# One round trip through DRAM for the softmax denominators of four token blocks, in place of one for each block

### What is the reference?

```python
h = _layernorm(x, axis=-1) * (1 + ca) + sa          # x: (4, 2048, 256), 16 heads of 16
qkv = einsum('bsm,qhdm->qbhsd', h, W_qkv)
attn = softmax(where(causal_mask, -1e30, Q @ K.T) * dk ** -0.5)
ctx = einsum('bhqk,bhkd->bhqd', attn, V)
x = x + ga * (concat(ctx) @ W_o.T)
h = _layernorm(x, axis=-1) * (1 + cb) + sb
probs = sigmoid(h @ router_w.T)                      # 8 experts, the best 2 weighted to sum 1
y_e = square(relu(h @ w1[e])) @ w2[e]                # widths 256 (4 experts) and 512 (4)
x = x + gb * sum(combine[:, e] * y_e)
```

### What does the change do?

`inverses_of` now serves a whole batch: it waits until all four groups of the batch have stored all their contexts and denominators, loads the denominators of four blocks at once (`sums` is four times as wide), and stores their inverses at once. It is called ahead of `fetch` of the first block of each batch, and it itself waits for its store; the waits of `fetch` for inverses and context stores are gone. VectorE inverts once in a batch, at chunk 32 (before: 64) of the stream in which the batch's first block is used (before: in the stream ahead of the one that uses a block).

```diff
--- before.py
+++ after.py
@@ -126,7 +126,7 @@
 
 HIDDEN_BLOCKS = NBLK - BPB
 WIDEN, MOD, GATE_INVERSE, FIRST_PLACES = 20, (30, 34, 38, 42), (60, 80, 100, 120), 140
-INVERT, CONTEXT, PROJECT, RESIDUAL, STATISTICS, DEVIATION = 64, 50, (56, 60), (66, 70), 75, 79
+INVERT, CONTEXT, PROJECT, RESIDUAL, STATISTICS, DEVIATION = 32, 50, (56, 60), (66, 70), 75, 79
 CENTRE, MODULATE, TRANSPOSE, ROUTE, PROBABILITY, RANK = 84, 90, (97, 101), 110, 120, 123
 SHARE, COUNT, OVER = 126, 136, 146
 SCORES_TO = {c: HG * (n // POINTS) + (1, 2, 2, 3, 4)[n % POINTS] for n, cs in enumerate(PLAN) for c in cs}
@@ -725,7 +725,7 @@
         empty_id = sb("empty_id", [P, TT], I32)
 
         work = [sb(f"work{k}", [P, KK * TB]) for k in range(4)]
-        sums = sb("sums", [P, H * TB // P])
+        sums = sb("sums", [P, BPB * H * TB // P])
         num, den, h2t = (w[:, :].rearrange("p (k t) -> p k t", k=KK) for w in work[0:3])
         centred, over, gated, xres = (w[:, :].rearrange("p (t d) -> p t d", t=TT) for w in work)
         row = sb("row", [P, TT, ROW])
@@ -874,16 +874,17 @@
                 for k in range(2):
                     pool.wait_ge(empty_out[k], 16 * ((FILLS + 1 - k) // 2) + 16 * TT * (1 - k))
 
-                def inverses_of(n):
-                    g, j = BPB * (n // BPB + 1) - 1, n % BPB
-                    pool.wait_ge(ctx_stored[j % 2], 32 * (2 * g + j // 2 + 1))
-                    if n:
-                        pool.wait_ge(inverse_out, 16 * n)
-                    nc.gpsimd.dma_start(sums[:, :], dens[n].rearrange("h (c t) -> (h c) t", t=H * TB // P)
-                                        ).then_inc(sums_in, 16)
-                    pool.wait_ge(inverted, n + 1)
-                    nc.gpsimd.dma_start(inverses[n].rearrange("h (c t) -> (h c) t", t=H * TB // P), sums[:, :]
-                                        ).then_inc(inverse_out, 16)
+                def inverses_of(b):
+                    for k in range(2):
+                        pool.wait_ge(ctx_stored[k], 64 * (NG // B) * (b + 1))
+                    if b:
+                        pool.wait_ge(inverse_out, 16 * b)
+                    nc.gpsimd.dma_start(sums[:, :], dens[b * BPB:(b + 1) * BPB].rearrange(
+                        "n h (c t) -> (n h c) t", t=BPB * H * TB // P)).then_inc(sums_in, 16)
+                    pool.wait_ge(inverted, b + 1)
+                    nc.gpsimd.dma_start(inverses[b * BPB:(b + 1) * BPB].rearrange(
+                        "n h (c t) -> (n h c) t", t=BPB * H * TB // P), sums[:, :]).then_inc(inverse_out, 16)
+                    pool.wait_ge(inverse_out, 16 * (b + 1))
 
                 def fetch(n):
                     cols = slice(n * TB, (n + 1) * TB)
@@ -892,9 +893,6 @@
                         pool.wait_ge(over_out, 16 * n)
                     else:
                         pool.wait_ge(mod_steps, 2 + B)
-                    pool.wait_ge(inverse_out, 16 * (n + 1))
-                    g, j = BPB * (n // BPB + 1) - 1, n % BPB
-                    pool.wait_ge(ctx_stored[j % 2], 32 * (2 * g + j // 2 + 1))
                     for k in range(KK):
                         heads = slice(k * H // KK, (k + 1) * H // KK)
                         nc.gpsimd.dma_start(num[:, k, :], contexts[heads.start * VW:heads.stop * VW, cols].rearrange(
@@ -926,11 +924,10 @@
                     nc.gpsimd.dma_start(acc[n * TB:(n + 1) * TB, :].rearrange("(t p) d -> p t d", p=P),
                                         over[:, :, :]).then_inc(over_out, 16)
 
-                inverses_of(0)
                 for n in range(HIDDEN_BLOCKS):
+                    if n % BPB == 0:
+                        inverses_of(n // BPB)
                     fetch(n)
-                    if n + 1 < HIDDEN_BLOCKS:
-                        inverses_of(n + 1)
                     name_tokens(n)
                     send(n)
                     store_over(n)
@@ -1052,8 +1049,8 @@
                     dve.wait_ge(used_done, 1)
                     nc.vector.tensor_copy(keep.used[:, :], keep.first[:, :]).then_inc(used_done, 1)
 
-                def invert(n):
-                    dve.wait_ge(sums_in, 16 * (n + 1))
+                def invert(b):
+                    dve.wait_ge(sums_in, 16 * (b + 1))
                     nc.vector.reciprocal(sums[:, :], sums[:, :]).then_inc(inverted, 1)
 
                 def normalise_contexts(n):
@@ -1137,9 +1134,9 @@
                                 gate_inverse(GATE_INVERSE.index(c))
                             if c == FIRST_PLACES:
                                 first_places()
-                        if c == INVERT and 0 <= n + 1 < HIDDEN_BLOCKS:
-                            invert(n + 1)
                         if n >= 0:
+                            if c == INVERT and n % BPB == 0:
+                                invert(n // BPB)
                             if c == CONTEXT:
                                 normalise_contexts(n)
                             if c in PROJECT:
```

### What does the profiler show before the change?

The page is one execution under the profiler, slowest core; times in us unless marked ns, Lnnn a source line. Parts: engine busy times, 40 slices in busy tenths (PEclk is TensorE's granted clock), DMA queues, the critical chain, the costliest instruction groups (busy, mean ns, idle before and its releaser), DMA issues. The chain is left out here.

```text
span 2893.9 us, 49398 instructions
## 1 busy us (share of the span) xinstructions
PE 2566.4 (89%) x16192; PEld 1304.6 (45%) x16192; DVE 2201.7 (76%) x5304; ACT 1734.6 (60%) x3557; POOL 652.5 (23%) x683
## 2 busy tenths in 40 slices
PE   6886899999999999999999999999997569999990
PEld 5771233333333333333333333333332559999990
DVE  6987998888888788878878787887831757777771
ACT  3560267777666566666666666666676237777770
POOL 2224332100010101011010101101011235555653
PEclk8995699999999999999999999999999679999995
DMA  4889778503203314041331404123011535555548
GB/s 144 282 290 281 283 281 284 172 9 97 71 30 92 79 42 116 9 116 36 85 92 33 112 19 107 50 71 105 9 57 55 185 111 88 92 89 90 91 75 247
DMA packets 217599, 331.29 MB, mean 114 GB/s; under 512 B 27024, under 2 KB 157584, under 8 KB 217360
## 3 DMA queue, kind: packets, MB, share of 16 engines
q1 hardware_dynamic: 137728, 170.68, 20.1%
q0 software_dynamic: 58512, 136.67, 18.5%
q10 hardware_dynamic: 21120, 20.97, 2.3%
HBM read 140.23 MB, written 187.20 MB: 113 GB/s over the span
## 5 line engine op out<-in xcount | busy, mean ns | idle before, releaser
L985 ACT ACTIVATE probs<-ps 128x512 f32<-128x512 f32 (+3 forms) x2560 | 1198.4, 539 | 742.1 <-PE ps L1269 378.8
L1009 DVE TENSOR_REDUCE early<-ps 128x1 f32<-128x512 f32 x1536 | 1002.9, 684 | 155.9 <-PE ps L1191 151.6
L1191 PE MATMUL ps<-kh,qs 96*128 96x512 bf16 (+3 forms) x2560 | 902.8, 369 | 89.7 <-DVE early L1009 30.2
L1265 PE MATMUL ps<-qs,kh 99*128 99x512 bf16 (+3 forms) x2560 | 844.4, 355 | 53.1 <-DMA qs<-neg 35.0
L1281 PE MATMUL ps<-probs,vs 128*32 128x512 f32 (+3 forms) x5120 | 608.7, 548 | 0.0
L1191 PEld LDWEIGHTS ps<-kh,qs 96*128 96x128 bf16 x2560 | 251.9, 100 | 721.0 <-DVE early L1009 300.6
L1005 DVE CUSTOM_DVE_ANT_0 junk<-ps,causal 128x128 bf16<-128x128 f32 (+3 forms) x1024 | 480.8, 484 | 64.0 <-PE ps L1191 59.2
L1265 PEld LDWEIGHTS ps<-qs,kh 99*128 99x128 bf16 x2560 | 249.1, 98 | 333.0 <-ACT probs L985 188.2
L1680 POOL DMA_INDIRECT acc<-y,to x156 | 250.2, 1604 | 121.4 <-ACT y L1735 75.7
L920 POOL DMA_INDIRECT rows_out<-row,place_a x96 | 95.1, 991 | 736.2 <-DVE place_a L700 692.3
L1269 PE MATMUL ps<-ident_b,causal_b 128*128 128x128 bf16 x1024 | 218.1, 224 | 0.0
(11 more groups left out here) (227 smaller groups left out, 3027.2 us busy)
## 6 DMA issues: line engine op xcount, KB each, us to landing
rows_out<-row POOLq DMA_DIRECT2D x129, 544.0 KB, 3.5
xg<-rows_out SPq DMA_DIRECT2D x39, 544.0 KB
v_ones<-vt SPq DMA_DIRECT2D x16, 1024.0 KB, 6.4
vs<-v_ones SPq DMA_DIRECT2D x16, 1024.0 KB, 6.8
contexts<-ctx_out SPq DMA_DIRECT2D x64, 256.0 KB
q_parts<-parts SPq DMA_DIRECT2D x32, 384.0 KB, 3.8
k_parts<-parts SPq DMA_DIRECT2D x32, 384.0 KB, 4.6
qs<-q_parts SPq DMA_DIRECT2D x64, 192.0 KB, 3.5
```

Source lines behind the costliest of these rows:

```text
L985: nc.scalar.activation(probs[u % PB][:, h, q0:TB], bank(s % SB)[:, q0:TB], ACT.Exp, scale=SCALE).then_inc(exp_done, 1)
L1009: nc.vector.tensor_reduce(early[:, h, t, k0 // CW:k0 // CW + 1], tile, AX.X, ALU.max).then_inc(max_done, 1)
L1191: nc.tensor.matmul(tile[:, 0:w], qh[a % HR][0:STACK, t * P:(t + 1) * P], kh[a % HR][0:STACK, k0:k0 + w], start=True, stop=True).then_inc(m ...
L1265: mm = nc.tensor.matmul(bank(s % SB)[:, q0:TB], kh[a % HR][:, kt * P:(kt + 1) * P], qh[a % HR][:, j * TB + q0:(j + 1) * TB], start=True, s ...
```

### What were the times without the change?

| | |
|---|---|
| median of 3 runs | 2895.7 us (2894.1 to 2908.89) |
| the profiled execution's own time | 2895.7 us |
| its span | 2893.9 us |
| TensorE matmul busy | 2566.4 us (89%) |
| VectorE busy | 2201.7 us (76%) |
| ScalarE busy | 1734.6 us (60%) |
| GpSimd busy | 652.5 us (23%) |
| mean granted TensorE clock | 0.935 |

### What was predicted before the run?

TensorE sets the attention stage's pace, running ahead of VectorE only by four PSUM banks. Three batch-start stops losing 8 us each, less 1 for lighter work, give +23 us: 2918 us, range 2904 to 2931.

### Did it help?

The kernel now needs 0.77% more time.

| | before | after |
|---|---|---|
| median | 2899.9 us (8 runs) | 2921.6 us (8 runs, 2907.7 to 2937.8) |
| ratio to before | 1 | 1.0077, 95% interval 1.0056 to 1.0097 |
| span of the profiled execution | 2893.9 us | 2918.7 us |
| TensorE / VectorE busy | 2566.4 / 2201.7 us | 2574.0 / 2201.2 us |
| mean granted TensorE clock | 0.935 | 0.929 |

A forecast was written before the change was run, and what follows sets the result against it.

The forecast's parts named there:

- The stop at chunk 32: VectorE in each batch's first block: sums wait for the last context store; first batch resumes near 780.5, stopping about 10 us.
- The product at chunk 50: First batch's contexts' product on VectorE: inverses' store and five loads end near 791.5 us, adding 0 to 2 us wait.
- What the banks hide: TensorE's lead over VectorE by four PSUM banks: hides about 2 of some 10.5 us, so 8 are lost.
- Three times the same: First block of each of three batches: same order, so 3 times 8 us, less 1 for lighter work, +23 us.
- The lighter work: VectorE: three reciprocals replace twelve, saving about 1.3 us in all, none of it waited for; 1 us taken off the sum.
- The rival: Experiments' rival: batched work itself costs (wider transfer and reciprocal, GpSimd held by its own store); no chance given.
- Two of the expectations: Early store: at most 2 us wait at chunk 50; small round trips: stops only at three batches' first blocks, ratio 1.006 to 1.009.

### Why was the prediction right?

It forecast a slower kernel, 2918 us in a range of 2904 to 2931, by a sum of 23 us more than before; 2921.6 us was measured, 21.7 us more. The mechanism and the direction were right; that the size fits as well as it does is partly luck, as the points below show. The main cause of the outcome is shown: in each of the three batches VectorE stands 8.6 to 9.9 us at chunk 32 for the denominators, TensorE stops behind it, and when the steps were moved to later chunks, so that these stops fell to 0.4 to 1.2 us, the same batched kernel took 0.998 of the time of the kernel before, while the kernel before with its steps moved alike took 1.001.

- **The stop at chunk 32.** Predicted: the last store of contexts is issued 0.3 us after VectorE has come to chunk 32; the sums arrive late, and VectorE goes on behind the reciprocal near 780.5 us, a stop of about 10. Measured: it stood 8.60 us, began the reciprocal at 779.48 and went on with chunks at 781.15, 10.3 us late. The stop was right, but its working held two errors that nearly cancel: the stores landed at 774.5 and not at 775.5, and the time of 780.5 leaves the load of the sums only 3.25 us, less than the 5.9 or less that was written; it took 4.9. The store is issued so late because it stands behind 24 loads in SyncE's queue: put ahead of them it was issued at 762.5 in place of 770.9.
- **The product at chunk 50.** Predicted: it comes near 791.5 us, with 0 to 2 us of wait. Measured: 793.8 us, with no wait there, and 0.4 us at most in another batch. The loads landed near 793.4, later than predicted (x took 7.2 us), but VectorE came later too, 12.7 us behind the stop in place of 10.8, as TensorE's chunks came at a lower clock. With the reciprocal at chunk 48 the stop of 10 us appeared at the product instead, and the kernel took 1.0088 of the time before: it is one chain of latencies from the store to the product, and its end counts.
- **What the banks hide.** Predicted: of the stop, about 2 us are hidden by the four PSUM banks, 8 are lost. This term was too low. TensorE stood for 9.30 us of VectorE's 10.35 (8.60 and the reciprocal's 1.75), so only about 1 was hidden; and behind the stop came a cost that the sum left out. The granted clock was 0.54 between 774 and 782 us and 0.61 between 782 and 790, where it had been 1.00 in both before: TensorE went on at the lower of its levels, 1.2 GHz, with matmuls of 0.61 us for 0.38. By the trace's time at that level, 781.8 to 788.3 us, this is an estimated 3 us more. The step of the first batch grew by 12.1 us, which is 9.3 and about 3. The Trainium skill, in "TensorE: Matmul & The Clock Gate", section "Part 1: The HAM clock gate", says that the array's clock is halved when the engine has been idle and released by activity; the trace agrees, with 0.54 in the stretch of the stop and 1.00 again behind 790.
- **Three times the same.** Predicted: 3 times 8 us, less 1. Measured: the steps (from the turn of one group to the next) that hold the three batch starts grew by 12.1, 5.4 and 6.8 us, together 24.3. The stops were alike (TensorE stood 9.30, 9.73 and 10.28 us), and each had a stretch at the lower clock behind it. What differs was left out of the sum: in the kernel before, at the turns of the second and third batch, GpSimd's five loads for the block ran beside SyncE's small loads of the negated maxima, which took 6.2 and 7.5 us to land; TensorE waited 3.35 and 3.29 us for them and went on at the lower clock for some 6 us (granted clock 0.50 from 1257 to 1263 us and 0.51 to 0.50 from 1755 to 1761). The change moves the five loads behind the stop; the same small loads then landed in 2.2 us, and at both turns the wait and the slow stretch are gone. So the total was met because two omissions went against each other: a stop cost up to 12 us and not 8, and two of the three steps no longer lost what they had lost at their turn. With a small round trip in each block's own stream, which moves the five loads of all twelve blocks behind chunk 32, the eleven such waits, 32.0 us, shrank to one of 0.7. No run moves these loads alone.
- **The lighter work.** Predicted: worth 1.3 us of VectorE. The three wide reciprocals took 5.3 us in place of 6.6 for twelve, as predicted. What that is worth in time is not shown: with the stops taken away, the batched form was 7.4 us faster than the form with twelve small reciprocals at the same places (0.998 against 1.001, intervals that overlap), but its traces put this at the two turns where the waits for the negated maxima are gone. The rival, that the wide work costs time, is refuted: with small transfers and reciprocals at the changed places the three stops were still 8.5 to 9.0 us and the kernel took 1.0185 of the time before, and with the wide ones at later places the loss was gone.

Two of the expectations clearly fell, and both at the second link of the chain, from the reciprocal to the product. With the context store issued ahead of the 24 loads in the changed kernel, the stop at the reciprocal vanished but one of 7.9 to 9.3 us stood at the product, since the block's loads now shared the DMA engines with the heads' loads: x took 11.7 us to land in place of 7.2. And with a small round trip in each block's own stream, all twelve blocks stopped and not three: the 18 chunks from the reciprocal to the product, 10.8 us, are shorter than the way from the reciprocal to the landing of the block's loads, 16.4 us in the second block. The Trainium skill advises in "DMA: Bandwidth & Descriptors", section "Rules for kernel authors", to coalesce many small transfers, and, to overlap, to issue early and wait late. Here the second decided: the batched form was 0.26% ahead where both forms had room, while the change as made, with the shorter lead, cost 0.8%.

### What carries over to other kernels?

When several round trips are merged into one, the merged one must wait for the last of its inputs, while the first of its users keeps its place: lay the whole chain (store, load, operation, store, load) from the last input against the first user, in microseconds of the timeline. Moving one link only moved the stop (the store alone, the reciprocal alone); with the reciprocal and the product both later, the product some 23 us behind the issue of the last store, it was gone. Where TensorE is the pacing engine, count a stop of some 10 us as longer than itself, since the matmuls behind it ran at the lower clock for 4 to 7 us. And ask of every transfer that a change moves what it ran beside: a large load beside small ones that TensorE waits for went with some 3 us of wait at a turn.

### What did the runs show of the hardware?

- A stop of TensorE of 9.3 us was followed by some 6 us at the lower clock (matmuls of 512 columns at 0.61 to 0.63 us against 0.38), 3 us of work lost by estimate. Waits at the start of a step, up to 4.3 us, had such a stretch behind them in some steps and not in others: in the kernel before, matmuls of 512 columns took 0.61 us behind a wait of 2.55 us (at 878 us) and 0.39 behind one of 3.16 (at 1884 us). Why is open.
- Three loads of negated maxima, 16 KB each, landed in 2.2 us when nothing large ran beside them, and in 6.2 to 7.5 us beside the block's five loads.
- The landing time of the same load of 512 KB was 6.5 us in the kernel before, 7.2 after the change, and 11.7 when the heads' and V's loads ran beside it; the load of V (1024 KB) took 7.4 us before and 13.9 there.
- VectorE's reciprocal of 128x256 took 1.75 us, 3.2 times that of 128x64 (0.548 us).
